# A gated feed-forward layer on one core: first-stage weights ahead of x, half sums and ternary sums moved, and unit 1's weights ahead of the stores

## What was changed

Loads: unit 0's stage of weights is loaded before the first rows of x, and unit 1's window of streamed weights is loaded before the sums' transpose, the next rows of x and the stores of a group, instead of behind them. Opening: the first stage's maxima are taken, its value rows scaled and its first two blocks transposed before x is transposed; the first 256 rows of x are scaled on VectorE instead of ScalarE. Group 0: high halves of the next rows come after the first copy of the following unit; the operands and sums of unit 0 are made in another order. Group 1: the magnitudes of unit 7 and the last half sums of the down weights come behind unit 0's first copy, and the mean, the rounding and the transposes of the down weights come a unit later. Group 2: the ternary sums are made pair by pair, between the sums of the quantised rows. The diff, cut to its core (left out are the declarations of two semaphores and the guard of the mean's matmul, which moves to unit 1):

```diff
@@ -142,7 +142,7 @@
...
         raw = [stage_flat[:, FF:2 * FF]] + rows[1:]
-        ROUND_ORDER = (2, 3, 1, 0)
+        ROUND_ORDER = (2, 1, 3, 0)
         vb = tmpw[:, :, :, :].rearrange("p s j n -> p (s j n)")[:, 0:FF // 2].bitcast(F16)
@@ -414,9 +415,9 @@
...
+            load_stage(0)
             load_rows(xres[:, 0, :, :], 0, 0, x0_loaded[0])
             load_rows(xres[:, 1, :, :], 0, 1, x0_loaded[1])
-            load_stage(0)
             load_stage(1)
@@ -450,7 +451,7 @@
...
                 for u in range(NU):
-                    if more or u < NU - 1:
+                    if u > 0 and (more or u < NU - 1):
                         load_weights(n + u, u)
@@ -474,8 +475,8 @@
...
                 load_weights(NU + u, u)
-                if u in (2, 3, 4):
-                    turn_down(u - 2)
+                if u in (3, 4, 5):
+                    turn_down(u - 3)
                 if u == 2:
@@ -488,15 +489,18 @@
...
                     turn_first(2, 1, 0)
+            load_weights(2 * NU, 0)
             turn_sums(2, 1, 0)
...
                 units(g, (g + 1) % 2, True)
+                load_weights((g + 1) * NU, 0)
                 turn_sums(g + 1, 1, (g + 1) % 2)
...
             units(G - 2, 1, True)
+            load_weights((G - 1) * NU, 0)
             turn_sums(G - 1, 1, 1)
@@ -611,21 +615,21 @@
...
-            def sum_ternary():
-
-                pool.wait_ge(down_turned, 16 * KD)
-                pool.wait_ge(down_ready, TG)
-                for k in range(NU):
-                    pool.tensor_tensor(tern_t1(k), tern_block(k, 0, 1), tern_block(k, 0, 0),
-                                       ALU.subtract).then_inc(tsum_ready, 1)
-                    pool.wait_ge(tsum_ready, 4 * k + 1)
-                    pool.tensor_tensor(tern_block(k, 0, 1), tern_block(k, 1, 1), tern_block(k, 0, 1),
-                                       ALU.subtract).then_inc(tsum_ready, 1)
-                    pool.tensor_tensor(tern_t2(k), tern_block(k, 1, 1), tern_t1(k),
-                                       ALU.subtract).then_inc(tsum_ready, 1)
-                    pool.wait_ge(tsum_ready, 4 * k + 3)
-                    pool.tensor_tensor(tern_t4(k), tern_block(k, 1, 0), tern_t2(k),
-                                       ALU.subtract).then_inc(tsum_ready, 1)
+            def sum_ternary(k):
+
+                if k == 0:
+                    pool.wait_ge(down_turned, 16 * KD)
+                    pool.wait_ge(down_ready, TG)
+                pool.tensor_tensor(tern_t1(k), tern_block(k, 0, 1), tern_block(k, 0, 0),
+                                   ALU.subtract).then_inc(tsum_ready, 1)
+                pool.wait_ge(tsum_ready, 4 * k + 1)
+                pool.tensor_tensor(tern_block(k, 0, 1), tern_block(k, 1, 1), tern_block(k, 0, 1),
+                                   ALU.subtract).then_inc(tsum_ready, 1)
+                pool.tensor_tensor(tern_t2(k), tern_block(k, 1, 1), tern_t1(k),
+                                   ALU.subtract).then_inc(tsum_ready, 1)
+                pool.wait_ge(tsum_ready, 4 * k + 3)
+                pool.tensor_tensor(tern_t4(k), tern_block(k, 1, 0), tern_t2(k),
+                                   ALU.subtract).then_inc(tsum_ready, 1)
@@ -641,28 +645,29 @@
...
-            def group(g):
-
-                sum_quantised(g - 1, 0)
-                sum_quantised(g - 1, 1)
-                rms(2 * g + 2, 0)
-                sum_quantised(g - 1, 2)
-                split_rows(g + 1, 0)
-                sum_quantised(g - 1, 3)
-                split_sums(g + 1, 0)
-                sum_quantised(g - 1, 4)
-                sum_quantised(g - 1, 5)
-                sum_quantised(g - 1, 6)
-                rms(2 * g + 3, 2)
-                sum_quantised(g - 1, 7)
+            def group(g, first=False):
+
+                for k in range(NU):
+                    if k == 2:
+                        rms(2 * g + 2, 0)
+                    if k == 7:
+                        rms(2 * g + 3, 2)
+                    sum_quantised(g - 1, k)
+                    if k == 2:
+                        split_rows(g + 1, 0)
+                    if k == 3:
+                        split_sums(g + 1, 0)
+                    if first:
+                        sum_ternary(k)
                 split_rows(g + 1, 1)
...
             prepare(2)
-            sum_ternary()
-            with pool.Fori(0, 6) as r:
-                group(2 * r + 2)
+            group(2, True)
+            with pool.Fori(0, 5) as r:
                 group(2 * r + 3)
+                group(2 * r + 4)
+            group(G - 3)
             group(G - 2)
@@ -797,21 +802,19 @@
...
             act.dma_start(cnd, cond).then_inc(nw_loaded, 16)
+            sum_rows(0, 0)
+            sum_rows(0, 1)
             for p in range(2):
...
                     square(2 * p + half, 2 * p + half, xres[:, p, half, :])
-                if p == 1:
-                    sum_rows(0, 0)
-                    sum_rows(0, 1)
-                act.wait_ge(rstd_ready, 2 * p + 2)
-                for half in range(2):
-                    w = xres[:, p, half, :]
-                    at = 2 * p + half
-                    act.activation(w, w, ACT.Copy, scale=rstd[:, at:at + 1]).then_inc(xn_ready, 1)
             act.wait_ge(winv_ready, 1)
...
             act.activation(w, w, ACT.Copy, scale=winv[:, 0, 1:2]).then_inc(wgate_scaled, 1)
+            act.wait_ge(rstd_ready, 4)
+            for half in range(2):
+                w = xres[:, 1, half, :]
+                act.activation(w, w, ACT.Copy, scale=rstd[:, 2 + half:3 + half]).then_inc(xn1_ready, 1)
@@ -826,24 +829,24 @@
...
             weight_high(0, 0)
+            weight_high(0, 1)
             act.wait_ge(hs_ready, TG)
...
             high_operand(A12)
-            weight_high(0, 1)
             weight_high(0, 2)
+            weight_high(0, 3)
             high_sum(S3)
-            high_operand(A22)
+            copy_p1(0, 0)
             high_sum(S1)
-            weight_high(0, 3)
-            copy_p1(0, 0)
             weight_high(0, 4)
             high_sum(S2)
+            high_operand(A22)
             sum_rows(1, 0)
+            weight_high(0, 5)
             copy_p7(0, 0)
-            weight_high(0, 5)
             sum_rows(1, 1)
+            weight_high(0, 6)
             high_sum(S4)
-            weight_high(0, 6)
             output_scale(0)
@@ -880,6 +883,8 @@
...
                 copy_p1(c, c)
+                if c in (3, 6):
+                    high_rows(1, c // 4)
                 magnitude(0, c - 1)
@@ -918,19 +923,16 @@
...
                     high_sums(1, c // 4)
-                if c in (2, 5):
-                    high_rows(1, c // 4)
                 if c == 7:
                     sum_magnitudes(2, 1)
-                    sum_magnitudes(3, 0)
-                    sum_magnitudes(3, 1)
-            magnitude(0, NU - 1)
...
                     copy_p1(n, u)
+                    if rounding and u == 0:
+                        magnitude(0, NU - 1)
                     if u > 0:
@@ -945,11 +947,15 @@
...
                             high_rows(g + 1, 1)
-                    if rounding and u in (1, 2, 3, 5):
-                        add_round(min(u - 1, 3), 0)
+                    if rounding and u == 0:
+                        sum_magnitudes(3, 0)
+                    if rounding and u in (2, 3, 4, 5):
+                        add_round(u - 2, 0)
                     gelu2(n, u)
-                    if rounding and u in (1, 2, 3, 5):
-                        add_round(min(u - 1, 3), 1)
+                    if rounding and u == 0:
+                        sum_magnitudes(3, 1)
+                    if rounding and u in (2, 3, 4, 5):
+                        add_round(u - 2, 1)
                     gelu1(g, u)
@@ -985,6 +991,11 @@
...
                                   ALU.bitwise_and).then_inc(wpow_ready, 1)
+                if c > 0:
+                    scale_value(c)
+
+            def scale_value(c):
+                s = c % 2
                 dve.wait_ge(winv_ready, c + 1)
@@ -1132,11 +1143,13 @@
...
             flat = scaleT[:, :, :].rearrange("p k b -> p (k b)")
+            row_scales(0)
             dve.wait_ge(scale_mm, 1)
...
                               apply_absolute_value=True).then_inc(smax_ready, 1)
+            scale_value(0)
             dve.wait_ge(scale_mm, KD + 1)
@@ -1146,6 +1159,10 @@
...
                               ALU.bitwise_and).then_inc(sone_ready, 1)
+            dve.wait_ge(rstd_ready, 2)
+            for half in range(2):
+                w = xres[:, 0, half, :]
+                dve.tensor_scalar(w, w, rstd[:, half:half + 1], None, ALU.mult).then_inc(xn0_ready, 1)
             dve.wait_ge(spow_mm, 1)
@@ -1178,29 +1195,26 @@
...
             s3f, s1f, s2f = (sf[:, s, :, :] for s in range(3))
-            scale_first(0)
-            scale_first(1)
-            row_scales(0)
-            scale_first(2)
-            scale_first(3)
+            for m in range(TG):
```

(46 more changed lines are left out.)

## What the kernel has to compute

```python
def _L0_cond_ref(x, cond, norm_w, up_w, down_w):      # x (64,128,512), cond (64,128)
    def act_quant(x):
        scale = 127.0 / jnp.clip(jnp.max(jnp.abs(x), axis=-1, keepdims=True), 1e-05, None)
        return jnp.clip(jnp.round(x * scale), -128.0, 127.0) / scale
    def weight_quant(w):
        scale = 1.0 / jnp.clip(jnp.mean(jnp.abs(w)), 1e-05, None)
        return jnp.clip(jnp.round(w * scale), -1.0, 1.0) / scale
    scale = cond @ norm_w.T + 1.0                      # norm_w (512,128)
    ms = jnp.mean(x * x, axis=-1, keepdims=True)
    h = x * (scale[:, None, :] * jax.lax.rsqrt(ms + EPS))
    u = h @ up_w.T                                     # up_w (4096,512)
    val, gate = jnp.split(u, 2, axis=-1)
    h = val * jax.nn.gelu(gate, approximate=False)
    hq = h + jax.lax.stop_gradient(act_quant(h) - h)
    wq = down_w + jax.lax.stop_gradient(weight_quant(down_w) - down_w)   # down_w (512,2048)
    return hq @ wq.T + x
```

## The kernel as it stood

| What | Before |
| --- | --- |
| Time, median of 3 runs | 1497.61 us |
| Profiled execution, its own time | 1496.88 us |
| Span of that execution in the trace | 1495.1 us |
| TensorE (PE) busy | 1435.5 us, 96% of the span |
| VectorE (DVE) busy | 1088.8 us, 73% |
| ScalarE (ACT) busy | 708.3 us, 47% |
| GpSimd (POOL) busy | 732.1 us, 49% |
| Mean granted TensorE clock | 0.995 of full |
| Data moved by DMA | 271.75 MB, 182 GB/s mean |

### One profiled run, no edit

One profiled execution on the slowest core, in us unless ns is written; L12 is line 12 of the kernel. 1 busy time (PEld: TensorE's weight loads), 2 busy tenths in 40 slices (PEclk: granted clock), 3 DMA queues, 4 the chain that ended last, 5 costly groups with the idle time before them and its releaser, 6 DMA issues.

```text
span 1495.1 us, 32988 instructions
## 1 busy us (share of the span) xinstructions
PE 1435.5 (96%) x12868; PEld 1264.6 (85%) x12868; DVE 1088.8 (73%) x1489; ACT 708.3 (47%) x1158; POOL 732.1 (49%) x876
## 2 busy tenths in 40 slices
PE   6898999799999999999999999999999999999997
PEld 4776887688888888888888888888888888888885
DVE  6776876586767778676777767677786767777666
ACT  6776653344535344453535445353544435354342
POOL 4674126654536455454545545464554536456340
PEclk9999999899999999999999999999999999999999
DMA  5477776357576555757666575765557666555623
GB/s 171 185 258 245 199 192 200 108 155 227 173 208 188 175 164 158 224 177 203 192 166 170 155 224 183 201 196 155 184 158 218 183 180 210 140 193 154 208 107 85
DMA packets 175574, 271.75 MB, mean 182 GB/s; under 512 B 125248, under 2 KB 125824, under 8 KB 158400
## 3 DMA queue, kind: packets, MB, share of 16 engines
q1 hardware_dynamic: 174816, 269.39, 60.8%
q10 hardware_dynamic: 608, 0.30, 0.1%
HBM read 212.63 MB, written 27.39 MB: 161 GB/s over the span
## 4 chain that ended last, share of the span: by engine, by line
PE 48%; issue 20%; POOL 18%; DMA 5%; SPq 4%; DVE 3%; ACT 2%; POOLq 0%; DVEq 0%; ACTq 0%
PE banks L1389 37%; PE banks L1539 8%; DMA wwin<-ws_scratch 3%; POOL stage L638 2%; POOL stage L636 2%; POOL stage L642 2%; SPq L414 2%; POOL xs L578 1%; DMA xin<-in_x_dram 1%; SPq L387 1%; POOL stage L536 1%; PE banks L1363 1%; PE banks L1528 1%; POOL tmpw L543 1%; POOL ssum L562 1%
## 5 line engine op out<-in xcount | busy, mean ns | idle before, releaser
L1389 PE MATMUL banks<-hT,wwin 128*128 128x256 f16 x7680 | 868.3, 273 | 35.9 <-DMA wwin<-ws_scratch 9.4
L1389 PEld LDWEIGHTS banks<-hT,wwin 128*128 128x128 f16 x7680 | 748.4, 98 | 133.3 <-DMA wwin<-ws_scratch 13.2
L1389 PE MATMUL banks<-hT,wres 128*128 128x256 f16 x3072 | 358.5, 273 | 2.6 <-DVE wres L995 2.6
L1389 PEld LDWEIGHTS banks<-hT,wres 128*128 128x128 f16 x3072 | 301.0, 98 | 38.5 <-DVE hT L1171 2.3
L636 POOL TENSOR_TENSOR stage<-q 128x256 f16<-128x256 f16 x112 | 87.6, 782 | 392.8 <-DVE q L1065 392.8
L1016 DVE TENSOR_TENSOR tcd<-banks,tcd 128x512 f32<-128x512 f32 x128 | 88.1, 688 | 188.1 <-PE banks L1389 188.0
L1046 DVE TENSOR_TENSOR runmax<-tcd,runmax 128x1024 f32<-128x1024 f32 x112 | 156.4, 1397 | 73.0 <-ACT tcd L759 71.3
L768 ACT ACTIVATE tcd<-tcd,unscale 128x512 f32<-128x512 f32 x128 | 92.5, 722 | 145.9 <-DVE tcd L1016 145.9
L733 ACT COPY ta<-banks 128x512 f32<-128x512 f32 x128 | 75.0, 586 | 179.7 <-PE banks L1389 179.7
L1055 DVE TENSOR_TENSOR h<-h,banks 128x1024 f32<-128x1024 f32 x128 | 154.7, 1210 | 0.0
L776 ACT ACTIVATE tcd<-banks,unscale 128x512 f32<-128x512 f32 x128 | 88.1, 688 | 128.1 <-PE banks L1389 127.6
(11 more groups left out here) (146 smaller groups left out, 1391.0 us busy)
## 6 DMA issues: line engine op xcount, KB each, us to landing
wwin<-ws_scratch SPq DMA_DIRECT2D x120, 1280.0 KB, 5.9
xres<-in_x_dram SPq DMA_DIRECT2D x68, 256.0 KB, 6.9
out_dram<-xres SPq DMA_DIRECT2D x128, 128.0 KB, 2.5
xin<-in_x_dram SPq DMA_DIRECT2D x60, 256.0 KB, 4.2
ws_scratch<-wwin SPq DMA_DIRECT2D x8, 1280.0 KB, 5.7
stage<-in_L_cond_up_w_dram SPq DMA_DIRECT2D x16, 512.0 KB, 5.0
sc<-scale_scratch SPq DMA_DIRECT2D x60, 128.0 KB, 4.4
q<-in_L_cond_down_w_dram SPq DMA_DIRECT2D x2, 1024.0 KB, 7.5
```

The lines of the kernel that those rows point to most:

```text
L1389: last = pe.matmul(ps[:, jj * TH:(jj + 1) * TH], wtile(u, w, w_part, jj, k), hT[:, par, a, a_part, k, :], start=fresh and first, stop=jj = ...
```

## Forecast, written ahead of the run

TensorE sets the time, so only idle time in the opening stages and at group boundaries can be had. Gains of 8, 8, 6, 3 and 2 make 27 us, less 3 for reappearing waits: 1497.6 - 24, about 1474 us, range 1462 to 1486.

## Timing with the edit

The edit saved 0.65% of the run time.

The kernel after takes 1486.70 us (median of five runs, 1482.15 to 1490.03) against 1497.46 us before (now five runs, 1491.7 to 1498.91): the ratio is 0.9935, with a 95% interval of 0.9912 to 0.9958. That is 10.8 us, faster as forecast, but less than half of the 24 us forecast, and 0.7 us outside the range.

The account below looks back on a forecast made before the run.

Parts of the forecast that it names:

- the term of 3 us for waits that reappear on the next engine: Whole kernel: 3 us set against the 27 us of gains, as with the down weights' rounding squeezed into later units.
- the streamed weights, forecast 8 us: Unit 1's load queues behind a group's stores; issued once its window is free, about 8 of 9.4 us go.
- the strongest way to the other side: At some 13 boundaries the early 1,280 KB load delays transposed sums, about 3 us each: 39 us lost, 1513 us.
- the ternary sums, forecast 8 us: Group 2: dealt out pair by pair, they let the next rows' rstd come in unit 1; about 8 us off.
- the first copies of ScalarE, forecast 6 us: Half sums, magnitudes or high halves ahead of the copy now come behind it; about 6 of 8.6 us off.
- unit 0, forecast 3 us: Opening: TensorE idles 6.35 us; weights turned before x is there give 3, as x itself lands later.
- The clock, forecast 2 us: Granted clock of 0.86 and 0.95 after two stalls costs 1.7 + 2.9 us; 2 us taken back.

## Review

### Why the forecast gain was too large

**The main cause of the outcome.** The gain of 10.8 us is the gain of one part, the load of unit 1's weights ahead of the stores: put alone into the kernel before, it took 1486.19 us (0.9939 of the time before) against 1486.70 (0.9935) for the whole change. All other parts together brought nothing on balance, because two of them gave back what the others won: the ternary sums dealt out in the order chosen (alone 1495.89 us, ratio 1.0003), and the rounding of the down weights without a free unit before its last quarter (with that unit put back, 1475.80 us).

The step of the prediction that failed is the term of 3 us for waits that reappear on the next engine: it took work that is dealt out later to cost almost nothing at its new place. In group 1 the waits that reappeared cost 7.3 us, and the pairs alone gave 7.3 us in group 2 and took 7.8 in group 3. The mechanism of the largest gain was right. A kernel with both orders put right was not run.

**Right: the streamed weights, forecast 8 us.** The prediction said that these loads queue behind the stores, and that issued first they would land early. Of the 9.4 us that it counted, 7.2 us in nine pieces lay behind 330 us, each of them in unit 1 of a group; the other 2.2 us lay late in group 1, ahead of any such stores. The 7.2 us went to nothing, and the steady part took 1076.5 us instead of 1086.0, 9.5 us less. Between 494 and 1450 us alone TensorE was idle 8.3 us before and 1.5 us after. What the 9.5 us have beyond these waits is no more than this part varies by: in six traces of kernels with the loads moved it took 1075.1 to 1078.0 us. SyncE's list of the kernel before and of the kernel after at the same boundary (start us, us of issue, queue, line, operation, tensors, times):

```profile
422.61 5.10 SPq L414 DMA_DIRECT2D out_dram<-xres  x8
427.75 4.12 SPq L395 DMA_DIRECT2D wwin<-ws_scratch  x2
```

```profile
411.56 0.88 SPq L396 DMA_DIRECT2D wwin<-ws_scratch  x1
...
421.89 5.07 SPq L415 DMA_DIRECT2D out_dram<-xres  x8
430.75 0.34 SPq L396 DMA_DIRECT2D wwin<-ws_scratch  x1
```

Before, eight stores took 5.1 us of the queue, and two loads of weights were issued behind them; the first was late for unit 1. After, that load is issued at 411.56 us; the one left behind the stores waits for its window, which TensorE still reads, and not for the queue. The Trainium skill, "Perfetto Trace Analysis", section "DMA Instruction — HWDGE (DVE, Sync)", says that the span of a load in such a list is its issue and not the moving of its data; the trace agrees, since a transpose issued at 194.48 us in the kernel after occupied the queue for 7.14 us and landed 9.2 us after its start.

**Not borne out: the strongest way to the other side.** It said that 1,280 KB ahead of the transposed sums would cost 3 us at each of some 13 group boundaries. With the loads moved alone there was no wait for transposed sums behind 330 us.

**Half right: the ternary sums, forecast 8 us.** The 9.0 us wait did go, and group 2 took 8.4 us less. The prediction saw that the rstd of the next rows (the factor that VectorE scales them by) comes early once the pairs of ternary sums are dealt out, and it does, at 256.4 us instead of 269.3. It left out the second rstd, which stands behind seven of the eight pairs, and gave these pairs no price at their new place: that step failed. GpSimd waits for ScalarE and VectorE early in group 2 (busy 28.01 of 43.20 us from 239.0 us on), and after 282 us it runs without a stop, so that the rows of the next group come late a second time. The chain of the kernel after (start us, us, what):

```profile
281.59 0.63 ACT xs L707
282.29 2.28 POOL xs L582 x2
284.56 0.64 POOL tmpw L623
...
310.18 0.20 POOL msq L530
310.52 0.70 POOL rstd L533
311.22 0.64 POOL stage L640
...
323.10 4.79 DMA hT<-xs
327.99 0.63 ACT xs L707
328.68 0.51 POOL xs L582
```

It lies on GpSimd from 282 us to the rstd at 310.52 us; VectorE scales those rows, and TensorE waits 2.8 us for the gate sum behind them. The same delay runs on through the splitting of the rows into halves and two transposes. In this trace it cost 4.5 us at the start of group 3, and 60 matmuls behind the stop took 8.39 us where 60 take 6.71 elsewhere:

```profile
132.18 6.71 PE L1404 MATMUL banks<-hT,wwin 128*128 128x256 f16 x60 [1.40 <-ACT ta L738]
...
335.85 8.39 PE L1404 MATMUL banks<-hT,wwin 128*128 128x256 f16 x60 [4.51 <-DMA hT<-xs]
```

With the pairs put earlier in GpSimd's list, so that two more of them are done before it stops for ScalarE, both waits fell to 0.3 us and the kernel took 1478.91 us, 7.8 us less than the kernel after. So it was the order of the list, not the amount of work. How much of the 7.8 us belongs to the second wait stays open: in another trace of the unchanged kernel after that wait was 0.46 us.

**Wrong: the first copies of ScalarE, forecast 6 us.** The prediction said that ScalarE is held up by work that stands ahead of these copies and that moving it behind them takes 6 us off; it noted that the rounding is squeezed into later units, with 3 us in all for such waits. The copies' waits did go from 8.6 to 1.4 us, but that shortened neither group. Two of the four, 2.09 us each, stood in group 0, and they were not its limit: from the first product of its unit 1 to that of unit 7 it took 87.42 us before and 87.65 after, while the waits for other copies of ScalarE grew there from 3.8 to 6.8 us. A third, 1.34 us at the end of group 0, is still there (1.40). The fourth, 3.1 us in group 1, went, yet group 1 ended 1.4 us later than before, because of the rounding. Before, the four quarters of the down weights were rounded in units 1, 2, 3 and 5. They pass through one buffer (`tmpw`), so that VectorE can clip a quarter only when the transpose of the one before has landed, and the free unit 4 hid the transpose of the third; after, it is 2, 3, 4 and 5 with none free. The waits of VectorE, of ScalarE and of TensorE in the kernel after, the first two from 195 to 225 us and the last in group 1:

```profile
DVE tmpw L1138 <- DMA tern<-tmpw: 5.0, 1, 5.0
...
ACT tcd L764 <- DVE h L1047: 6.3, 1, 6.3
...
PE banks L1404 <- ACT tb L744: 5.5, 3, 4.6
```

VectorE's clipping waits 5.0 us for a transpose, holds up VectorE's list with the gated product, ScalarE waits 6.3 us for that and then copies too late, and TensorE stands for 4.6 us. The matmuls behind the stop are slower too:

```profile
209.45 5.77 PE L1404 MATMUL banks<-hT,wwin 128*128 128x256 f16 x36 [4.57 <-ACT tb L744]
```

As many matmuls of the same line and shape took 4.11 us at 156.62 us. The granted clock was 0.72 of full between 209.5 and 215.5 us, a mean of the two levels, 1.2 and 2.4 GHz. With the last quarter rounded and clipped one unit later, group 1 ended at 216.88 us instead of 224.22, which is also 6.0 us earlier than in the kernel before, and the kernel took 1475.80 us, 10.9 us less than the kernel after. Of these, 7.3 us are group 1; the wait at the start of group 3 was also short in this trace, as it was in the second trace of the unchanged kernel after. The term for waits that reappear had the right place and a size of 3 us; in group 1 alone it was 7.3.

**Wrong: unit 0, forecast 3 us.** The idle time of 20.00 - 14.82 = 5.18 us between 18 and 38 us is 1.2 less than before, but the first product started at 22.64 us instead of 21.29, and in the last unit of group 0 the two kernels were level, 132.31 against 132.18 us. The condition's loads landed at 8.3 us instead of 5.7, behind the stage of weights now loaded beside them. That was not the limit: with these loads first they landed at 3.9 us, and the last unit of group 0 moved by 0.6 us only. The kernel after led by 0.42 us at the first product of unit 1 (40.35 against 40.77 us). What does limit group 0 was not taken apart further; the chain of both traces lies on GpSimd's scaling and differences of each stage and its waits there, and their starts for unit 1 agree within 0.04 us (32.52 and 32.48).

**The clock, forecast 2 us.** The stretches with a granted clock of 0.86 and 0.95 went to 1.00, but the two new stops of the trace, of 4.57 and 4.51 us, brought 1.66 and 1.68 us of slow matmuls back.

### What to carry to other kernels

A wait on the critical path that goes because work is dealt out later is only won if the engine that does the work has idle time where it is put: look for that engine's idle stretches ahead of its next deadline, and place the work there. Where several pieces pass through one buffer and a transpose, an idle unit between two of them may be what hides the transpose; moving all of them later may close that gap even though each by itself has time. When parts of a change can be tried alone, try them: here one part carried the whole gain, and two others hid about 8 and 11 us by where they stood in a list.

### What the runs showed of the hardware

GpSimd's sums of 128x256 float16 elements vary: of 112 of one line, the shortest took 661 ns, the median 669 and the longest 1650. The long ones lie on a maximum of VectorE that reads two operands from SBUF: 13 of the 112 took over 1.6 us, all beside such a maximum, and none of the other 99 took over 1.12. The maximum can take longer too, 1.47 us below where it takes 1.22 without company. Both engines in the kernel after, VectorE first, then GpSimd (start us, us):

```profile
288.02 1.47 DVE L1057 TENSOR_TENSOR runmax<-tcd,runmax 128x1024 f32<-128x1024 f32 x1
```

```profile
287.41 1.00 POOL L631 TENSOR_TENSOR stage<-tern,tmpw 128x256 f16<-128x256 f16 x1
288.37 1.65 POOL L640 TENSOR_TENSOR stage<-q 128x256 f16<-128x256 f16 x1
```

The Trainium skill, "SBUF — State Buffer", section "Who interferes with whom", says that a VectorE instruction with two SBUF inputs contends with a GpSimd instruction that reads SBUF. The trace agrees: the instruction of 1.65 us begins while VectorE's maximum runs and ends at 290.02 us, 0.53 us after it, nearly its usual length of 0.67. Spans on GpSimd are rough, and no run here took either instruction away, so what this cost the change is not shown.
